# Top-2 MoE kernel: three groups of expert 0 drawn from the first six token batches

**Profiler page.** How to read it: one execution, slowest core, us unless ns; L and a number is a source line. 1 busy time by engine, 2 the same in 40 slices (tenths; PEclk the granted TensorE clock), 3 DMA queues, 4 the chain that set the end, 5 groups by cost and what they waited for, 6 DMA issues and landing times.

```text
span 487.9 us, 10718 instructions
## 1 busy us (share of the span) xinstructions
PE 416.4 (85%) x3096; PEld 381.9 (78%) x3096; DVE 299.3 (61%) x794; ACT 245.0 (50%) x591; POOL 223.8 (46%) x190
## 2 busy tenths in 40 slices
PE   4999999999999921699898998998979989889960
PEld 3999999999999921588787887886868878778750
DVE  2534586886867788266476575665755755755650
ACT  2435455454653532345555655646546556556550
POOL 0000011011010434347667767767577676776771
PEclk9999999999999975689999999999999999999995
DMA  7467767667586521248887887778778878778784
GB/s 252 156 216 231 247 188 229 208 220 238 186 246 213 178 62 50 78 125 166 181 169 124 159 154 122 147 131 151 149 121 156 157 124 159 143 128 155 125 153 61
DMA packets 36689, 78.71 MB, mean 161 GB/s; under 512 B 9248, under 2 KB 9632, under 8 KB 36016
## 3 DMA queue, kind: packets, MB, share of 16 engines
q0 software_dynamic: 16512, 39.64, 44.5%
q1 hardware_dynamic: 20144, 38.67, 25.3%
HBM read 50.90 MB, written 35.78 MB: 178 GB/s over the span
## 4 chain that ended last, share of the span: by engine, by line
DMA 40%; PE 30%; issue 13%; DVE 4%; ACT 4%; POOL 3%; POOLq 2%; SPq 2%; ACTq 0%; DVEq 0%
DMA out<-y_out,scatter_ix 19%; PE ps_xc L1002 15%; DMA rows<-xc_rows,gather_ix 14%; DMA x_in<-in_xT 6%; PE ps_rows L1118 3%; ACT y_out L592 3%; PE ps_lora L994 1%; DMA bias_col<-in_base_bT 1%; PE ps_list L1048 1%; DVE xc L652 1%; POOL out L412 1%; PE ps_lora L995 1%; PE ps_lora L996 1%; POOL rows L404 1%; PE ps_y L994 1%
## 5 line engine op out<-in xcount | busy, mean ns | idle before, releaser
L412 POOL DMA_INDIRECT out<-y_out,scatter_ix x70 | 115.4, 1649 | 53.5 <-issue 25.9
L404 POOL DMA_INDIRECT rows<-xc_rows,gather_ix x76 | 78.5, 1032 | 41.1 <-issue 26.1
L994 PE MATMUL ps_hid<-g_hi,w_hi 128*128 128x256 f32 x288 | 82.2, 285 | 2.2 <-DVE g_lo L932 2.2
L995 PE MATMUL ps_hid<-g_lo,w_hi 128*128 128x256 f32 x288 | 81.8, 284 | 0.0
L996 PE MATMUL ps_hid<-g_hi,w_lo 128*128 128x256 f32 x288 | 81.7, 284 | 0.0
L1118 PE MATMUL ps_rows<-ident,rows 128*128 128x128 f32 x296 | 46.0, 291 | 32.1 <-DMA rows<-xc_rows,gather_ix 32.0
L1118 PEld LDWEIGHTS ps_rows<-ident,rows 128*128 128x128 f32 x296 | 32.4, 144 | 43.2 <-issue 34.1
L926 DVE COPY gate_table<-rows 128x8 f32 (+1 forms) x74 | 14.8, 205 | 76.4 <-DMA rows<-xc_rows,gather_ix 76.2
L994 PE MATMUL ps_y<-w_hi,h_hi 128*128 128x512 f32 x144 | 60.0, 417 | 0.0
L994 PEld LDWEIGHTS ps_hid<-g_hi,w_hi 128*128 128x128 f32 x288 | 55.5, 193 | 4.2 <-DVE g_lo L932 1.8
L932 DVE TENSOR_TENSOR g_lo<-ps_rows,g_hi 128x512 fp32r<-128x512 f32 x74 | 48.1, 687 | 16.9 <-ACT g_hi L578 16.8
(11 more groups left out here) (137 smaller groups left out, 852.6 us busy)
## 6 DMA issues: line engine op xcount, KB each, us to landing
x_in<-in_xT SPq DMA_DIRECT2D x32, 256.0 KB, 4.2
w_raw<-in_weights SPq DMA_DIRECT2D x16, 512.0 KB, 4.5
xc_rows<-xc SPq DMA_DIRECT2D x32, 256.0 KB, 2.2
out<-in_x SPq DMA_DIRECT2D x30, 256.0 KB, 4.1
b_sb<-in_b SPq DMA_DIRECT2D x8, 256.0 KB, 4.0
rows<-xc_rows,gather_ix POOLq DMA_INDIRECT x76, 4.3
out<-y_out,scatter_ix POOLq DMA_INDIRECT x70, 5.0
base_nat<-in_base_w SPq DMA_DIRECT2D x1, 1024.0 KB, 5.1
```

The costliest lines, as they stand in the source:

```text
L404: pool.indirect_dma_start(rows[a][:], None, xc_rows, bass.IndirectOffsetOnAxis(ap=gather_ix[a][:, 0:1], axis=0))\
L412: pool.indirect_dma_start(out, bass.IndirectOffsetOnAxis(ap=ix[a][:, 0:1], axis=0), y[a][:], None, compute_op=ALU.add).then_inc(scattered[ ...
L994: pe.matmul(dst, sta[0], mov[0], start=start, stop=False)
L995: pe.matmul(dst, sta[0], mov[1], start=False, stop=False)
```

**Starting point.**

| | before |
|---|---|
| median of 3 runs | 491.83 us |
| profiled execution, its time | 489.72 us |
| profiled execution, its span | 487.9 us |
| mean granted TensorE clock | 0.958 |
| TensorE busy | 416.4 us (85% of the span) |
| VectorE (DVE) busy | 299.3 us (61%) |
| ScalarE (ACT) busy | 245.0 us (50%) |
| GpSimd (POOL) busy | 223.8 us (46%) |

**Computes.**

```python
out = jnp.einsum('btc,oc->bto', x, W_base) + b_base
h = jnp.einsum('btc,erc->bter', x, As)
lora = jnp.einsum('bter,eor,be->bto', h, Bs, w)
xc = out + lora * SCALING
...
cos_scores = jnp.einsum('bsd,ed->bse', x_norm, c_norm)
route_scores = jnp.einsum('bsd,ed->bse', x, w_route)
logits = cos_scores + route_scores
gates = _top_k_softmax(logits, TOP_K)
h = jax.nn.gelu(jnp.einsum('bsd,edh->bseh', x, w1) + b1, approximate=False)
expert_out = jnp.einsum('bseh,ehd->bsed', h, w2) + b2
out = jnp.einsum('bse,bsed->bsd', gates, expert_out)
```

**Modification.** Expert 0's list after six batches, cut to 768 slots, feeds groups 0, 1 and 2; if it is shorter, the open slots are filled so that later tokens start at slot 768. Their gathers, transposes and products are written between the steps of the last batch and of its routing. In the batches the row one-hots follow directly behind the column one-hots, one batch sooner; GpSimd makes some low halves of the weights (`w_lo`) in every batch; the starts of the lists come from one multiply and one sum on VectorE; SP places the lists by DMA. Some buffers change place in SBUF and PSUM so that both stages can hold theirs at once. `w_raw` chunks are loaded in the order of two of the first and two of the second matrix per expert.

```diff
+    EARLY = 3
+    EARLY_BATCHES = B - 2
+    EARLY_SLOTS = EARLY * SLOTS
+    EARLY_COLS = EARLY_SLOTS // P
+    LATE_COLS = (B - EARLY_BATCHES) * TB
...
+        def later_groups(eng, stage):
+
+            eng.wait_ge(starts_step, 1)
             first = 0
...
                 last = eng.value_load(starts[0:1, e + 1:e + 2], min_val=0, max_val=LIST // 2 * (e + 1) - 2) + 2
-                stage(first, e, 0)
-                stage(first + 1, e, 1)
-                with eng.Fori(first + 2, last) as g:
+                if e:
+                    stage(first, e, 0)
+                    stage(first + 1, e, 1)
+                with eng.Fori(first + 2 if e else EARLY, last) as g:
                     stage(g, e, 2)
...
+            sp.wait_ge(starts_step, 1)
+            sp.wait_ge(lists_made, 1)
             for e in range(1, E):
+                first = sp.value_load(starts[0:1, e:e + 1], min_val=0, max_val=LIST // 2 * e) + 2
+                if e > 1:
+                    sp.wait_ge(lists_placed, 16 * (e - 1))
+                sp.dma_start(lists[:, bass.ds(2 * first, LIST)], lists_apart[:, e, :]).then_inc(lists_placed, 16)
                 sp.wait_ge(gathered[1], 16 * e)
...
+            def gather(g, a):
+
+                wait(pool, rows_turned, 2 * g + a - 1)
+                wait_before(pool, (early_listed, 1), ix_placed, 2 * g + a + 1)
+                early = isinstance(g, int) and g < EARLY
+                pool.indirect_dma_start(rows[a][:], None, xc_rows[0:EARLY_BATCHES * TB * P, :] if early else xc_rows,
+                                        bass.IndirectOffsetOnAxis(ap=gather_ix[a][:, 0:1], axis=0))\
+                    .then_inc(gathered[a], 16)
...
                 if last:
                     for t in range(2):
-                        at = slice((NT - 2 + t) * P, (NT - 1 + t) * P)
-                        pool.dma_start(out[at, :], x[at, :]).then_inc(scattered[t], 16)
-                    for n in weight_chunks(0):
-                        weights_low(n)
+                        weights_low(slice(W2_AT + (2 + t) * WCH, W2_AT + (3 + t) * WCH), TB + 3 + t)
+                    for a in range(2):
+                        at = slice((NT - 2 + a) * P, (NT - 1 + a) * P)
+                        pool.dma_start(out[at, :], x[at, :]).then_inc(scattered[a], 16)
+                    for i in range(2):
+                        pool.wait_ge(xc_stored[i], 16 * (EARLY_BATCHES * TB // 2))
+                    pool.wait_ge(gates_stored, 16 * (EARLY_BATCHES + 1))
+                    for a in range(2):
+                        gather(0, a)
+                    unchosen_base(b)
+                    return
+                unchosen_base(b)
+                if before == 2:
+                    weights_low(bass.ds(b * WCH, WCH), 2 * b + 2)
+                else:
+                    for t in range(2):
+                        weights_low(slice(b * W2_AT + t * WCH, b * W2_AT + (t + 1) * WCH), 2 * b + t + 1)
 
             over_batches(pool, batch)
+            for a in range(2):
+                gather(1, a)
...
+            for a in range(2):
+                gather(2, a)
+            pool.wait_ge(out_init, 16 * (NT - 2))
+            for a in range(2):
+                scatter(0, a)
...
+                gather(3, a)
+            for a in range(2):
+                gather(4, a)
+            for a in range(2):
+                scatter(1, a)
...
 
+            for a in range(2):
+                gathered_high(0, a)
+            square(NT - 1, TB - 1, B - 1)
+            keep_scores(NT - 1, TB - 1)
             act.wait_ge(b1_in, 16)
             act.sem_inc(y_scaled, 2)
-            for a in range(2):
-                gathered_high(0, a)
+            for f in range(FC):
+                gelu(0, f, 0)
+            for a in range(2):
+                hidden_high(0, a)
+            for a in range(2):
+                gathered_high(1, a)
+            power(B - 1)
+            for a in range(2):
+                scale(0, a)
...
             def batch(b, before, last):
+                if last:
+                    last_batch(b)
+                    return
                 n = b * TB
...
+                linear_out(n + 2, 2)
+                if before:
                     row_one_hot(b - 1, 0)
-                linear_out(n + 2, 2)
-
-                if not last:
-                    lora_low(2 * b + 2, 0, b + 1)
-                    x_low(n + 6, 2)
-                else:
+                lora_low(2 * b + 2, 0, b + 1)
+                x_low(n + 6, 2)
+                if before:
                     row_one_hot(b - 1, 1)
                 linear_out(n + 3, 3)
-
+                if before:
+                    row_one_hot(b - 1, 2)
+                    row_one_hot(b - 1, 3)
...
+            def bound_early():
+
+                vec.wait_ge(chosen_summed, EARLY_BATCHES)
+                vec.wait_ge(base_made, EARLY_BATCHES + 1)
+                step = stepper(early_bounds, 0)
+                step(vec.tensor_scalar(early_from[:], chosen_sum[:, 0:1], -float(T // 2), None, ALU.add))
+                step(vec.tensor_scalar(chosen_sum[:, 0:1], chosen_sum[:, 0:1], float(EARLY_SLOTS), None, ALU.max))
+                step(vec.scalar_tensor_tensor(early_shift[:], early_from[:], float(T // 2), chosen_sum[:, 0:1],
+                                              ALU.add, ALU.subtract))
+                step(vec.tensor_scalar(slot_base[:, :, 0], slot_base[:, :, 0], early_shift[:], None, ALU.subtract))
+                vec.sem_inc(chosen_summed, 1)
+                step(vec.tensor_scalar(early_open[:], token_f[:, 0:EARLY_COLS], early_from[:], None, ALU.is_ge))
+                step(vec.tensor_scalar(early_full[:], early_from[:], float(EARLY_SLOTS - T // 2), None, ALU.is_ge))
+
+            def list_early():
+
+                vec.wait_ge(list_summed, EARLY_BATCHES + 1)
+                step = stepper(early_listed, 0)
+                step(vec.tensor_tensor(early_open[:], early_open[:], list_sums[:, 0, LATE_COLS:LATE_COLS + EARLY_COLS], ALU.mult))
+                step(vec.scalar_tensor_tensor(lists[:, 0:EARLY_COLS], list_sums[:, 0, 0:EARLY_COLS], float(T // 2), early_open[:],
+                                              ALU.add, ALU.add))
+                for a in range(2):
+                    vec.tensor_copy(gather_ix[a][:], lists[:, a:a + 1]).then_inc(ix_placed, 1)
+                late = slice(EARLY_COLS, EARLY_COLS + LATE_COLS)
+                step(vec.tensor_scalar(list_sums[:, 0, late], list_sums[:, 0, late], early_full[:], None, ALU.mult))
+
+            def last_batch(b):
+                x_low(NT - 1, 3)
+                linear_out(NT - TB, 0)
+                bound_early()
+                sum_lists(b - 2)
+                list_early()
+                route(b - 1)
+                lora_low(2 * b + 1, 1, b)
+                linear_out(NT - 3, 1)
+                gates_and_slots(b - 1)
+                col_one_hot(b - 1)
+                linear_out(NT - 2, 2)
+                row_one_hot(b - 1, 0)
+                for a in range(2):
+                    keep(0, a)
+                row_one_hot(b - 1, 1)
+                for a in range(2):
+                    gathered_low(0, a)
+                row_one_hot(b - 1, 2)
+                linear_out(NT - 1, 3)
+                row_one_hot(b - 1, 3)
...
+            last = B - 1
+            others = slice(1, E)
+            route(last)
+            for a in range(2):
+                keep(1, a)
+            for a in range(2):
+                hidden_low(0, a)
+            slots(last)
+            slot_rows(last)
+            slot_cols(last)
+            sum_chosen(last)
+            for a in range(2):
+                gathered_low(1, a)
+            sum_lists(last - 1)
...
+            vec.wait_ge(b2_first_in, 16)
+            for a in range(2):
+                add_bias(0, a, 0)
+            chosen_powers(last)
+            total_power(last)
+            invert_total(last)
+            gate(last)
+
...
-            vec.wait_ge(chosen_summed, B)
+                keep(2, a)
+            for a in range(2):
+                hidden_low(1, a)
+            for a in range(2):
+                gathered_low(2, a)
+
+            vec.wait_ge(chosen_summed, B + 1)
             step = stepper(tiles_step, 0)
             step(vec.tensor_scalar(tiles_i[:], chosen_sum[:], float(SLOTS - 1), None, ALU.add))
             step(vec.tensor_scalar(tiles_i[:], tiles_i[:], SLOTS.bit_length() - 1, None, ALU.logical_shift_right))
             step(vec.tensor_scalar(tiles_i[:], tiles_i[:], 3.0, None, ALU.max))
-            others = slice(1, E)
-            col_one_hot(B - 1, others)
-            for t in range(TB):
-                row_one_hot(B - 1, t, others)
-
...
+            col_one_hot(last, others)
+            for t in range(2):
+                row_one_hot(last, t, others)
+            for a in range(2):
+                add_bias(1, a, 0)
+            for t in range(2, TB):
```

(195 more changed lines are left out.)

223 lines of the change are left out of this document (86 added, 137 removed).

**Effect.** New time over old: 0.9662, so faster.

The changed kernel took 476.03 us (median of 4 runs, 473.46 to 479.36), against 492.46 us for the kernel before beside it. The ratio is 0.9662, 95% interval 0.9567 to 0.9758: about 16.4 us faster between the medians. The profiled execution took 474.85 us, span 473.0 us, granted clock 0.961. TensorE is busy 418.7 us (89%), VectorE 303.0 us (64%), ScalarE 247.5 us (52%), GpSimd 221.9 us (47%). The work is the same to 1 or 2%; the holes are smaller.

A forecast was written before the change was run, and what follows sets the result against it. Nothing is bound by TensorE where the change acts; VectorE becomes the limit. 14 us gained at group 3 less 2 us lost in the batches gives 12 us, so 479.5 us, range 471 to 488.

The forecast's parts named there:

- Three groups in the idle stretch, at most 22 us: Between last linear tile and steady expert loop: three expert 0 groups, 7.3 us each, fit into 23.4 us of idle TensorE.
- VectorE becomes the limit, and the gather of group 4 waits: Before the expert loop: VectorE limits; group 4's gather waits behind the other experts' lists and their placement; no separate size.
- The estimate of 14 us at group 3: In the expert loop: group 3's bias addition near 224 us instead of 238 us, 14 us gained.
- The row one-hots and the freed column one-hot: Last batch: VectorE loses two or three row one-hots (1.21 us each) and part of the column one-hot's wait (5.15 against 1.22).
- the 12 us that the groups cost it: VectorE before the expert loop: three groups' low halves, bias additions and index copies, estimated at 4 us a group.
- 2 us lost in the batches: In the batches: 2 us lost because GpSimd's w_lo now runs in every batch beside VectorE.
- The one-hot of 5.15 us: Last batch: VectorE's column one-hot took 5.15 us beside GpSimd's w_lo, against 1.22 us in the batch before.
- The other way out: Last batch: VectorE waits for the first gather; later steps slip 10 to 15 us, ending near 497 us; chance of slower 0.08.

**Why the forecast time held and its reason did not.**

The forecast was 479.5 us, 12 us faster; the kernel came 16.4 us faster, at 476.03 us, inside the range of 471 to 488. The reason given for it, three groups of expert 0's tokens put into TensorE's idle time, carries the smaller part: about 2 of some 16 us. That the time came out near was luck, since parts of the same diff that the sum did not price as gains brought 14.3 us.

**The main cause.** The gain is a shorter chain of routing and lists between TensorE's last linear product and the expert loop. The new batch order makes VectorE's row one-hots one batch sooner and spreads GpSimd's low halves of the weights, `w_lo`, over the batches. With it and with the starts of the lists and their placement taken off GpSimd, and no early group at all, the kernel takes 473.02 us against 487.2 us before: 14.3 us faster, ratio 0.9706, where the whole change gives 0.9662. The batch order alone gives 7.2 us: the norms of the last batch reach VectorE at 175.31 instead of 182.29 us, and 5.7 of these 7.0 us lie behind TensorE's last linear product. The starts and lists alone give 5.8 us. On one chip the whole change took 477.97 us and the kernel without early groups 480.12 us. So the three groups are worth about 2 us, and the intervals of the two ratios (0.9697 and 0.9732) overlap.

**"Three groups in the idle stretch, at most 22 us."** The forecast took 7.3 us a group and 23.4 us of idle TensorE. The bound held and the groups did go there: TensorE's work from 173 to 188 us rose from 1.93 to 12.15 us. The step that failed was to credit the gain to them. Idle TensorE time says how much fits in, not what ends it. Here VectorE's in-order chain of routing and lists ends it, and a group costs VectorE work in that very chain, about 3.6 us in the changed kernel's trace (it had been put at 4 us). Without the early groups the lists of the other experts are readied at 189.32 us, with them at 200.29 us, 11 us later (188.94 and 201.72 us where both ran on one chip).

**"VectorE becomes the limit, and the gather of group 4 waits."** The wait came as forecast, and the position too: the bias addition of group 3 was put near 224 us and came at 221.97 us. The wait proved to be where much of the lead went. In the changed kernel group 3's addition stands 3.6 us ahead of the kernel without early groups (225.52 us), group 4's only 1.0 us. With the gather numbers of group 4 taken from expert 0's own list, which is right only where expert 0 fills five groups, and nothing else changed, the kernel took 466.58 us, 6.4 us below the one without early groups on the same chip (473.02 us). Only then do the three groups bring clearly more than 2 us.

**The term that was missing.** The sum had no term for the eight small additions that make the starts of the lists and the seven register loads that follow, both on GpSimd, 8.3 us of the chain between the gathers of groups 0 and 1 (192.55 to 200.85 us). The diff moves them to VectorE and SP. Alone that brought the gather of group 1 from 200.85 to 195.67 us and made the kernel 5.8 us faster. The estimate of 14 us at group 3 was near for the wrong reason: it compared positions in time, and these hold whatever moved them. Of the 16.3 us by which that addition moved, 12.7 us come without any early group.

**The row one-hots and the freed column one-hot.** The forecast named both, two or three times 1.21 us and part of 5.15 less 1.22 us, but only as relief for VectorE against the 12 us that the groups cost it. They are the VectorE part of the new batch order, which by itself brings 7.2 us.

**"2 us lost in the batches."** Wrong in sign. A batch of the loop takes 18.9 us after and 19.5 us before. From 40 to 160 us TensorE stood 2.5 us waiting for VectorE's `x_lo` before, and 0.8 us with the new batch order alone; its busy time there rose from 117.54 to 119.14 us. The forecast saw only the cost of `w_lo` in every batch. That cost is real: in each batch one `x_lo`, the low half of a tile of inputs, takes 1.6 to 1.8 us beside `w_lo` instead of 0.68 us, and `w_lo` spread over the batches of the kernel before, without the new order, took 494.24 us against 491.12 us (ratio 1.0045), although it freed the column one-hot (1.22 instead of 5.15 us).

**The one-hot of 5.15 us.** It was read rightly as a wait beside GpSimd's `w_lo`. The Trainium skill, "SBUF — State Buffer", section "SBUF: two separate sides", says of the port pair that VectorE and GpSimd share: whichever of the two starts first holds it as an exclusive lock for its whole instruction, and a VectorE operation with both inputs in SBUF needs it, against a GpSimd operation that reads SBUF. The trace agrees and shows more: VectorE's one-hot, whose two inputs lie in SBUF, began at 169.91 us and ended at 175.06 us, 1.1 us behind the last of four `w_lo` in a row (168.94 to 173.96 us). Alone it takes 1.22 us, so by its length it was not let in between them.

**The other way out**, that VectorE would stand in the last batch waiting for the first gather, did not happen: VectorE came to both halves of that gather at 170.06 us and stood for neither. The end of the linear stage did get longer, by 2.2 us: its last seven linear outputs span 29.05 us (144.75 to 173.80 us) with the early groups and 26.85 us (145.41 to 172.26 us) without them.

What stays open: how the 7.2 us of the batch order divide between the sooner one-hots and the freed column one-hot, since only the spread `w_lo` was run alone. In that one trace, its kernel's slowest execution, the norms follow TensorE's last linear product by 5.5 us, against 9.4 us before and 3.7 us with the whole batch order, which would give most of it to the column one-hot; it is one trace and does not show it. Open too is whether the early groups as they stand are worth anything at all, since 0.9697 and 0.9732 overlap.

**What to carry to other kernels.**

Idle time of the main engine is a poor measure of what filling it brings when the filler's side work runs on the engine whose in-order chain ends the idle time: here 22 us of groups brought about 2 us. Price each moved piece on that chain, not on the idle engine. A large diff with one headline often carries smaller edits that shorten the chain directly: look in the chain of waits of the kernel before for every piece that the diff removes, and sum these first. When work is moved ahead, look for the first item behind it that still waits for the old chain, since there the lead is given back.

**What the runs showed of the hardware that was not expected.**

- Four GpSimd `w_lo` in a row held a VectorE one-hot until they were done: 5.15 us instead of 1.22 us. A single `w_lo` beside an `x_lo` in the changed kernel stretched that to 1.79 us from 0.68 us.
- Seven register loads on GpSimd take 4.1 us (195.55 to about 199.6 us), and eight additions of 128x1 integers 2.9 us by the timeline (192.55 to 195.45 us). On VectorE the product and the sum that replace the additions take 0.23 and 0.22 us.
- A placement of one list by SP's DMA, 128 rows of 32 numbers, took 1.78 us from issue to landing in the chain, and VectorE stood 2.82 us for it. The Trainium skill, "DMA: Bandwidth & Descriptors", section "Anatomy of one DMA — SWDGE (gpsimd) path", gives about 2.0 us of fixed time for a DMA whatever its size, for the path through GpSimd; this one, from SP's queue, is near it. It is the quickest of the seven placements: the median is 3.5 us and the longest 5.1 us.
